# Four staging buffers for the gate/up weights and two for the transposes in a fused attention and sparse FFN layer

### What is the reference?

```python
xn = layernorm(x)                         # x: (4, 2048, 2048) float32
s = attn(xn, w_atten, w_proj)             # 16 heads, rope, causal softmax, projection
def ffn(x, w_gate, w_up, w_down):         # w_gate, w_up: 2048 x 8192; w_down: 8192 x 2048
    h = silu(x @ w_gate) * (x @ w_up)
    h_sparse = sparsify_2to4(h)           # of every 4 neighbours the 2 largest by magnitude stay
    return h_sparse @ w_down
x = x + s * silu(ffn(xn))
```

### What was edited?

The gate/up loads get four staging buffers, one for each quarter of a block, each with a semaphore of its own, instead of two used in turn. The tile between transpose and store becomes two, used in turn with the two PSUM banks of the transposes. The transposes no longer wait for a store; the copy into a staging tile waits for the last store from that same tile. The number and size of the loads, casts, transposes, copies and stores are as before.

```diff
-              "dG0", "dG1", "dS", "dHT0", "dHT1", "dHTB",
+              "dG0", "dG1", "dG2", "dG3", "dS", "dHT0", "dHT1", "dHTB",
...
-    gstag2 = [A.alloc(NF * 128) for _ in range(2)]
+    gstag2 = [A.alloc(NF * 128) for _ in range(4)]
...
-    tpev = A.alloc(256, BF16)
+    tpev2 = [A.alloc(256, BF16) for _ in range(2)]
...
-    tpev_free = None
+    tpev_free = {}
...
         bank = 6 + tp_bank % 2
+        tslot = tp_bank % 2
+        tpev = tpev2[tslot]
         tp_bank += 1
...
-                [t_7, t_id, tp_read.get(bank), tpev_free],
+                [t_7, t_id, tp_read.get(bank)],
                 "PE" if icl == 3 else None)
         t_tp = tok
-        t_te = E("vector", lambda e, bank=bank: e.tensor_copy(
+        t_te = E("vector", lambda e, bank=bank, tpev=tpev: e.tensor_copy(
             tpev[:], ps[bank][:].bitcast(BF16)[:, 0:512]),
-            [t_tp, tpev_free], "DVE")
+            [t_tp, tpev_free.get(tslot)], "DVE")
...
-        tpev_free = t_hs
+        tpev_free[tslot] = t_hs
...
-            t_gl = kb.dma("sync", gstag2[qt % 2][:].rearrange("p (c d) -> p c d", d=128),
-                          srcw, "dG0" if qt % 2 == 0 else "dG1",
-                          [gstag_free.get(qt % 2)] +
+            t_gl = kb.dma("sync", gstag2[qt][:].rearrange("p (c d) -> p c d", d=128),
+                          srcw, ["dG0", "dG1", "dG2", "dG3"][qt],
+                          [gstag_free.get(qt)] +
...
-                gstag2[qt % 2][:].rearrange("p (c d) -> p c d", d=128)),
+                gstag2[qt][:].rearrange("p (c d) -> p c d", d=128)),
...
-            gstag_free[qt % 2] = t_gc
+            gstag_free[qt] = t_gc
```

More of the change, by code:

```diff
@@ L622, in emit_transpose @@
     def emit_transpose(ipg2, tc, slot, t_7):
-        nonlocal tpev_free, tp_bank
+        nonlocal tp_bank
         hsp = hsp3[slot % 3]
         bank = 6 + tp_bank % 2
+        tslot = tp_bank % 2
+        tpev = tpev2[tslot]
         tp_bank += 1
```

### What does the profiler show before the change?

One profiled execution on the slowest core, in us unless ns is written; L12 is line 12 of the kernel. 1 busy time (PEld: TensorE's weight loads), 2 busy tenths in 40 slices (PEclk: granted clock), 3 DMA queues, 4 the chain that ended last, 5 costly groups with the idle time before them and its releaser, 6 DMA issues.

```text
span 4365.4 us, 34830 instructions; the slowest of 8 cores (4310.9 to 4365.4 us)
## 1 busy us (share of the span) xinstructions
PE 2921.5 (67%) x12592; PEld 1236.3 (28%) x12592; DVE 1323.8 (30%) x2055; ACT 601.6 (14%) x1102; POOL 260.0 (6%) x308
## 2 busy tenths in 40 slices
PE   2387887878787784766666677665666635454498
PEld 0142342424234141223222233322322212121143
DVE  5523131322313121114444444444444411111000
ACT  1122213122131221001111111111111100000000
POOL 0000000000000000100000000000000011111010
PEclk7698888989888896888888888888888867777799
DMA  4302010110101103445333344344333189889786
GB/s 146 100 18 62 4 60 15 49 62 3 61 4 60 41 5 100 142 119 129 91 89 88 89 102 106 94 103 109 89 90 89 33 241 220 200 215 215 181 186 161
DMA packets 638887, 433.41 MB, mean 99 GB/s; under 512 B 139648, under 2 KB 598400, under 8 KB 638336
## 3 DMA queue, kind: packets, MB, share of 16 engines
q1 hardware_dynamic: 612352, 343.09, 30.3%
q0 software_dynamic: 26368, 88.10, 7.6%
HBM read 359.86 MB, written 71.30 MB: 99 GB/s over the span
## 4 chain that ended last, share of the span: by engine, by line
PE 51%; DMA 28%; DVE 12%; issue 5%; ACT 2%; SPq 1%; DVEq 0%; POOL 0%; ACTq 0%; POOLq 0%
PE ps L687 19%; DMA arena<-wd 10%; PE ps L345 6%; DMA arena<-wgu 6%; PE ps L395 5%; DMA arena<-d_wdb 4%; PE ps L441 4%; PE ps L795 3%; PE ps L458 3%; PE ps L464 3%; PE ps L429 3%; DVE arena L476 2%; PE ps L533 2%; DMA d_hT<-arena 2%; DMA arena<-wvT 2%
## 5 line engine op out<-in xcount | busy, mean ns | idle before, releaser
L687 PE MATMUL ps<-arena 128*128 128x512 bf16 x4096 | 1023.2, 412 | 30.7 <-DVE arena L663 30.7
L795 PE MATMUL ps<-arena 128*128 128x512 bf16 x2048 | 493.0, 404 | 368.8 <-DVE arena L772 302.0
L687 PEld LDWEIGHTS ps<-arena 128*128 128x128 bf16 x4096 | 429.1, 106 | 571.5 <-issue 172.8
L345 PE MATMUL ps<-arena 128*128 128x512 bf16 x1536 | 378.5, 403 | 58.1 <-DVE arena L325 58.1
L629 PE MATMUL ps<-arena 128*128 128x128 bf16 x512 | 57.8, 245 | 506.6 <-DMA d_hT<-arena 293.7
L795 PEld LDWEIGHTS ps<-arena 128*128 128x128 bf16 x2048 | 211.1, 104 | 650.4 <-issue 435.5
L476 DVE RECIPROCAL arena<-ps 1x512 f32<-1x512 f32 x32 | 107.1, 3346 | 757.7 <-PE ps L458 757.7
L663 DVE CAST arena<-arena 128x2048 bf16<-128x2048 f32 x128 | 157.1, 1228 | 465.9 <-DMA arena<-wgu 462.9
L445 ACT ACTIVATE arena<-ps 128x512 bf16<-128x512 f32 x384 | 229.3, 597 | 316.7 <-PE ps L441 312.4
L696 ACT ACTIVATE arena<-ps 128x256 f32<-128x256 f32 x256 | 97.0, 382 | 1005.5 <-PE ps L687 824.6
L345 PEld LDWEIGHTS ps<-arena 128*128 128x128 bf16 x1536 | 155.9, 102 | 274.1 <-issue 113.0
(11 more groups left out here) (71 smaller groups left out, 1818.8 us busy)
## 6 DMA issues: line engine op xcount, KB each, us to landing
arena<-wgu SPq DMA_DIRECT2D x128, 1024.0 KB, 9.8
arena<-wd SPq DMA_DIRECT2D x32, 2048.0 KB, 26.1
d_wdb<-arena POOLq DMA_DIRECT2D x16, 2048.0 KB, 19.0
arena<-d_wdb SPq DMA_DIRECT2D x16, 2048.0 KB, 16.4
arena<-xT SPq DMA_DIRECT2D x4, 4096.0 KB, 15.5
arena<-wkT SPq DMA_DIRECT2D x8, 2048.0 KB, 8.4
arena<-wvT SPq DMA_DIRECT2D x8, 2048.0 KB, 8.7
arena<-wqT SPq DMA_DIRECT2D x8, 2048.0 KB, 8.4
```

The lines of the kernel that those rows point to most:

```text
L345: tok = E("tensor", lambda e, f=f, h2=h2, bank=bank, tile=tile, wv_=wv_: e.matmul(ps[bank][:], wv_[:, f, h2 * 128:(h2 + 1) * 128], xnv[:, ...
L687: tok = E("tensor", lambda e, f=f, tc=tc, bank=bank, gv=gv: e.matmul(ps[bank][:], xnv[:, f, tc * 128:(tc + 1) * 128], gv[:, f, :], start=( ...
L795: tok = E("tensor", lambda e, ic=ic, bank=bank, wdv=wdv: e.matmul(ps[bank][:], wdv[:, ic, :], hTv[:, ic, :], start=(ic == 0), stop=(ic == ...
```

### How long did it take before?

| what | value |
|---|---|
| time, median of 3 | 4371.91 us (4363.22 to 4551.88) |
| profiled execution: time | 4366.99 us |
| profiled execution: span of the slowest core | 4365.4 us |
| spans of the 8 cores | 4310.9 to 4365.4 us |
| TensorE (PE) busy | 2921.5 us, 67% |
| VectorE (DVE) busy | 1323.8 us, 30% |
| ScalarE (ACT) busy | 601.6 us, 14% |
| mean granted TensorE clock | 0.836 of full speed |
| DMA | 433.41 MB, mean 99 GB/s |

### What happened to the run time?

The edit saved 9.6% of the run time.

The changed kernel takes 3952.65 us (median of 10 executions, 3935.92 to 4223.56), the kernel before 4373.72 us (4363.22 to 4551.88). The ratio is 0.904, with a 95% interval of 0.9019 to 0.906: 9.6% faster, some 420 us.

What follows compares the result with a forecast made beforehand. TensorE was taken to bound the gate/up loop by standing idle, held by stores and late casts. 16 pairs saving 443 us, plus perhaps 10 us at the first cast, gave 3920 us, between 3855 and 4030 us.

Steps and rivals of the forecast that it cites:

- The chain of the long stall: Start of a pair's second gate/up block: casts waiting for loads, then copy, store and transposes; one stall of 18.51 us.
- the casts' 462.9 us of waits for loads: Gate/up loop: weight casts ahead of the staging copy in VectorE's queue wait 462.9 us for loads.
- The length of a pair after, 68.7 us: Two gate/up blocks: first, matrix work alone, 29.7 us; second, with VectorE's sparsify chain, 39 us; 96.4 us before.
- forecast were 443: Gate/up loop: 16 pairs of blocks, each 27.7 us shorter, save 443 us.
- the low end of its range: 3855 us: gate/up second block nearer to TensorE's own pace, and a clock that rises as idle gaps go.
- The store no longer holds the transposes: Gate/up second block: with two staging tiles only VectorE's work is left, 39 us.
- the way to a slower kernel that was named: Gate/up loop: four loads delay small stores, costing 37.2 us per pair against 31.6 removed; near 4460 us; slower chance 0.01.
- Some 10 us: Start of the gate/up stage: TensorE's 30.7 us wait for the first cast loses perhaps 10 us.

### Why was the prediction right?

The forecast was 3920 us, in a range of 3855 to 4030, and faster by over 2% with a chance of 0.96; measured were 3952.65 us and a ratio of 0.904.

**The main cause.** In the kernel before, TensorE's in-order queue held the matmuls of a second block behind transposes that waited until an earlier transposed chunk had been stored. TensorE itself never touches that staging tile. With this wait alone taken away, two load buffers and one tile left as they were, the gate/up stage fell from 1553.8 to 1295.4 us and the kernel took 4133 and 4138 us (the kernel before beside it 4419 to 4457): 258 of the 445 us that the whole change took off the stage. Four load buffers on top bring it to 1196.2 us, and the second tile to 1108.6 us. Two tiles with the wait left on TensorE were not tried.

The trace shows how the wait cost time: in the kernel before, one copy ends at 2674.04 us, its store is issued at 2674.63 and, with the median landing of 2.4 us, is there at about 2677.0; the transposes start at 2677.16, after 4.34 us of idle TensorE, and VectorE then waits 4.80 us until the matmuls behind them have gone through ScalarE. The two engines took turns. The profile puts this wait down to L610, a comparison on VectorE that those transposes don't wait for, and a like one of 4.32 us in the next pair to the store; waits of this kind went when the wait for the store was taken away.

**The chain of the long stall was read rightly.** The prediction saw that the stall of 18.51 us at the start of a second block was made of casts that wait for loads, then a copy queued behind them on VectorE, then a store, then the transposes. The trace of before has the links (the two casts, the copy and the issue of the store, ahead of the transposes at 2663.86):

```profile
2648.62 1.23 DVE L663 CAST arena<-arena 128x2048 bf16<-128x2048 f32 x1 [6.99 <-DMA arena<-wgu]
2654.64 1.23 DVE L663 CAST arena<-arena 128x2048 bf16<-128x2048 f32 x1 [4.79 <-DMA arena<-wgu]
...
2659.71 0.42 DVE L635 COPY arena<-ps 128x512 bf16<-128x512 bf16 x1
...
2660.72 0.75 POOL L66 DMA_DIRECT2D d_hT<-arena  x1 [50.24 <-DVE arena L699]
```

Each part alone breaks one link only. With four load buffers alone the casts' waits were nearly gone, yet the stall was still 12.05 and 17.50 us in two blocks and the stage only 66.5 us shorter, since with four loads in flight the stores land late (7.7 and 13.5 us after issue in these blocks). With two tiles and no wait for the store, but two load buffers, the stall was 13.80 us, of which 6.67 + 4.09 us were casts waiting for loads. The two halves alone bring 66.5 us and 287 us (1553.8 - 1266.8), together 353, where the whole change brings 445. One figure was read too wide: the casts' 462.9 us of waits for loads were told as the loop's, but 114 us of them come before 1970 us, ahead of any second block. The sum did not use it.

**The length of a pair after, 68.7 us, was right.** It was put together from a first block on TensorE (29.7 us) and a second block on VectorE (4.9 us of casts and eight chunks of 4.26 us). One pair of the changed kernel takes 66.5 us (four in a row 66.5, 72.9, 68.6 and 71.0); over the stage 1108.6 / 16 is 69.3 us, with its start and end in it. That VectorE sets the pace of the second blocks was tested: 88.6 us of added VectorE work made the stage 67.2 us longer. So about three quarters of it counted. The rest is slack where TensorE is the later one, for instance in the chunk after the first wait, whose matmuls take 5.32 us in place of 3.66.

**The stage saved 445 us, forecast were 443.** Part of this agreement is luck. The prediction priced matmuls at 0.232 us as before and left the clock only to the low end of its range. In fact 144 matmuls in a row went from 33.44 to 31.62 us, which makes 16 first blocks some 26 us shorter than the sum had them. Against that, VectorE still lost time that the sum had at zero: 27.3 us of waits for stores and 4.5 us of casts that wait for a load (from 1970 us on).

**"The store no longer holds the transposes" was true, but the store was not out of the way.** The copy now bears the wait. With two tiles it is 27.3 us in all, with one tile 130.3 us and 88 us of stage. That is the mechanism of the way to a slower kernel that was named, four loads delaying the small stores. It exists: in one block the first three stores took 14.4, 11.4 and 4.8 us to land, in the one before 8.2, 8.5 and 6.8. The second tile absorbs most of it: VectorE's waits come to 1.7 us per pair, where that way had it lose 37.2.

**The terms that were mis-sized** are outside the loop. Some 10 us were to come from the start of the stage, where TensorE waits for the first cast; its wait went from 30.7 to 27.5 us, and the stage began 5 us earlier in the median (1932.7 to 1927.7). And the stages behind were counted as unchanged: from the last transpose to the first down matmul it is 5 us more, and the down stage, whose code is the same, takes 813.9 in place of 804.2 us. TensorE's wait there for casts of the down weights grew on all eight cores, by 9 to 48 us (302.0 to 333.6 us on core 2, 311.8 to 330.0 on core 5). Why was not tried and stays open; the other variants, with the same down code, had medians of 771 to 809 us, so a difference of 10 us need not come from the change.

On the two slowest cores, whose spans are 4365.4 and 3932.6 us, the 432.8 us between them are 14.6 from a stage that began earlier and 440.1 from the stage, less 4.6 up to the first down matmul and 17.3 in the down stage. The forecast had 453 (443 and 10), so 20 us are missing there. The rest of the 33 us between 3920 and 3952.65 is that the profiled execution of after lies 18 us under its median and that of before 5 us under its own.

### What carries over to other kernels?

Look at what an in-order engine waits for and ask whether that instruction needs it: a wait for a buffer that only the next engine writes belongs to that engine, and moving it there brought 258 of the 445 us here, though the copy then waited (13 to 63 us by core with one tile). Deeper load buffering made the small stores slow that share the DMA engines, so the second staging tile, worth 29 us with two loads in flight, was worth 88 us with four. Measure the parts together as well as alone, since four load buffers brought 66.5 us with the wrong wait in place and 158 us (1266.8 to 1108.6) without it.

### What did the runs show of the hardware?

- **Small stores behind large loads.** A store of 128 KB issued by GpSimd lands after 2.4 us when the DMA engines are quiet. Beside four 1 MB loads issued by SyncE the first ones of a block took 14.4, 11.4 and 4.8 us, and 8.2, 8.5 and 6.8 us in the block before; with two loads at a time the longest was 9.4 us. The Trainium skill says in DMA: Bandwidth & Descriptors, section Issuing engines are not separate DMA queues, that transfers run on the same 16 engines and interleave, whichever engine started them. The trace agrees: the store has a queue of its own, and that did not shield it.
- **The clock came back with the idle gaps.** In the kernel before, 16 matmuls right behind a wait of 4.34 us took 5.03 us and the 16 before that wait 3.66 us:

```profile
2669.16 3.66 PE L687 MATMUL ps<-arena 128*128 128x512 bf16 x16
...
2677.16 0.59 PE L629 MATMUL ps<-arena 128*128 128x128 bf16 x4 [4.34 <-DVE arena L610]
...
2677.54 5.03 PE L687 MATMUL ps<-arena 128*128 128x512 bf16 x16
```

  From 2677.54 to 2679.30 us the granted clock is 0.50, the lower of the two levels (1.2 GHz), and in the 16 before the wait it is 1.00. In the changed kernel 16 matmuls took 3.67 us after a wait of 1.03 us and 5.32 us after one of 3.04 us. With fewer long waits the granted clock of the stage rose from 0.85 to 0.96, and the same 4096 matmuls took 69.5 us less, about a sixth of the gain.
